# Main products that read their sign columns in four interleaved lanes

## What was changed

A main product now walks the 512 stored sign columns in four lanes: it takes four columns, leaves out twelve, takes four, and so on to the end of the 512, and then starts again four columns on. The signs are stored in SBUF in the order that makes the columns come out in PSUM as before; the host lays out the weight so. The idle products behind the last result are now twenty with 256 columns and eight with 512, all in plain order.

```diff
+LANES = 4
+RUN = 4
...
-                    done = nc.tensor.matmul(main[n % 2][:, :], halves[odd][:, k, half, :],
-                                            signs[:, n, k, :],
+                    done = nc.tensor.matmul(main[n % 2][:, :].rearrange("p (l a s) -> p l a s", l=LANES, s=RUN),
+                                            halves[odd][:, k, half, :],
+                                            signs[:, n, k, :].rearrange("p (a l s) -> p l a s", l=LANES, s=RUN),
                                             start=(m % MM == 0), stop=(m % MM == MM - 1))
...
             flat = signs[:, 0, 0, :]
-            for line, times in ((flat, 3),
-                                (flat.rearrange("p (a l s) -> p l a s", l=4, s=4), 9),
-                                (flat.rearrange("p (a l s) -> p l a s", l=2, s=4), 7)):
-                shape = list(line.shape)
-                to = ring[0][:, :] if len(shape) == 2 else \
-                    ring[0][:, :].rearrange("p (l a s) -> p l a s", l=shape[1], a=shape[2])
+            for width, times in ((NW // 2, 20), (NW, 8)):
                 for _ in range(times):
-                    nc.tensor.matmul(to, halves[1][:, 0, 0, :], line, start=True, stop=True)
+                    nc.tensor.matmul(ring[0][:, 0:width], halves[1][:, 0, 0, :], flat[:, 0:width],
+                                     start=True, stop=True)
...
+    ffn_wT = a["L0_ffn_weight"].T.reshape(H, -1, LANES, NW // LANES // RUN, RUN).transpose(0, 1, 3, 2, 4)
...
-        "ffn_wT": a["L0_ffn_weight"].T,
+        "ffn_wT": ffn_wT.reshape(H, -1),
```

## What the kernel has to compute

```python
out = jnp.einsum('boi,bih->boh', agg_w, x) + agg_b[:, :, None]
...
routing = jax.nn.softmax(router_logits.astype(jnp.float32), axis=1).astype(x.dtype)
in_scale = routing @ in_channel_scale
out_scale = routing @ out_channel_scale
wb = ste_sign(weight)
out = xf * in_scale @ wb.T * out_scale + bias
...
x = x + _L0_ffn_ref(_L0_cond_ref(x, cond_128, ...), ...)
```

## Baseline

| what | value |
|---|---|
| time, median of three runs | 1163.87 us |
| time of the profiled execution | 1162.18 us |
| its span | 1160.3 us |
| granted TensorE clock, mean | 1.0 of full speed |
| TensorE matmul busy | 1152.3 us, 99% |
| TensorE weight load busy (overlaps the matmuls) | 947.8 us, 82% |
| VectorE busy | 581.1 us, 50% |
| ScalarE busy | 210.7 us, 18% |
| GpSimd busy | 172.6 us, 15% |

### Profiler output for the unedited kernel

The page is one execution under the profiler, slowest core; times in us unless marked ns, Lnnn a source line. Parts: engine busy times, 40 slices in busy tenths (PEclk is TensorE's granted clock), DMA queues, the critical chain, the costliest instruction groups (busy, mean ns, idle before and its releaser), DMA issues.

```text
span 1160.3 us, 19273 instructions
## 1 busy us (share of the span) xinstructions
PE 1152.3 (99%) x7003; PEld 947.8 (82%) x7003; DVE 581.1 (50%) x1401; ACT 210.7 (18%) x426; POOL 172.6 (15%) x158
## 2 busy tenths in 40 slices
PE   7999999999999999999999999999999999999999
PEld 6778888888888888888888888888888888888887
DVE  5545555445555455554455554455544556544541
ACT  4831111110111111111111111101111111111010
POOL 3311011110111110111100111101111101111010
DMA  9931211211211112112112121122121121121200
GB/s 335 390 109 55 76 56 56 74 50 61 75 56 56 56 54 75 63 50 75 55 56 75 56 56 66 45 75 70 53 65 56 54 75 56 56 72 50 65 37 37
DMA packets 50560, 88.55 MB, mean 76 GB/s; under 512 B 4945, under 2 KB 9201, under 8 KB 50417
## 3 DMA queue, kind: packets, MB, share of 16 engines
q1 hardware_dynamic: 50352, 88.26, 22.3%
q10 hardware_dynamic: 192, 0.08, 0.0%
HBM read 54.75 MB, written 33.57 MB: 76 GB/s over the span
## 4 chain that ended last, share of the span: by engine, by line
PE 97%; ACT 2%; DVE 0%; issue 0%; POOL 0%; ACTq 0%; POOLq 0%
PE main L533 80%; PE ring L424 10%; PE small L435 3%; PE ring L460 2%; ACT signs L304 2%; PE ring L469 1%; PE small L442 1%; PE main L477 0%; PE ring L566 0%; ACT halves L310 0%; PE small L446 0%; ACT L350 0%; PE ring L493 0%; DVE halves L607 0%; ACT exps L322 0%
## 5 line engine op out<-in xcount | busy, mean ns | idle before, releaser
L533 PE MATMUL main<-signs,halves 128*128 128x512 f32 x4096 | 961.7, 393 | 2.2 <-ACT signs L304 1.1
L533 PEld LDWEIGHTS main<-signs,halves 128*128 128x128 f32 x4096 | 760.0, 188 | 162.7 <-ACT signs L304 4.7
L270 POOL TENSOR_TENSOR xs<-xs,bias_rows 128x512 f32<-128x512 f32 x128 | 161.0, 1287 | 923.2 <-PE ring L424 908.3
L649 DVE TENSOR_TENSOR results<-main,out_scale 128x512 f32<-128x512 f32 x128 | 88.2, 689 | 309.4 <-PE main L533 211.3
L601 DVE TENSOR_TENSOR y<-ring,bias_y 128x512 f32<-128x512 f32 x128 | 88.4, 692 | 204.0 <-PE ring L424 201.1
L424 PEld LDWEIGHTS ring<-mixed,xs 128*128 128x128 f32 x1024 | 119.7, 192 | 2.5 <-issue 0.2
L424 PE MATMUL ring<-mixed,xs 128*128 128x128 f32 x1024 | 120.2, 275 | 0.0
L310 ACT ACTIVATE halves<-y 128x512 fp32r<-128x512 f32 x128 | 79.9, 633 | 172.9 <-DVE y L612 172.9
L318 ACT ACTIVATE gate_parts<-small 128x128 f32<-128x128 f32 x32 | 8.8, 276 | 562.7 <-PE small L435 562.7
L653 DVE TENSOR_TENSOR results<-results,xs 128x512 f32<-128x512 f32 x128 | 101.3, 791 | 13.3
L607 DVE TENSOR_TENSOR halves<-y,halves 128x512 fp32r<-128x512 f32 x128 | 88.0, 688 | 13.4 <-ACT halves L310 7.3
(11 more groups left out here) (73 smaller groups left out, 158.2 us busy)
## 6 DMA issues: line engine op xcount, KB each, us to landing
xs<-in_x SPq DMA_DIRECT2D x128, 256.0 KB, 3.1
out<-results SPq DMA_DIRECT2D x128, 256.0 KB, 2.5
w_loaded<-in_ffn_wT SPq DMA_DIRECT2D x16, 1024.0 KB, 9.1
bias_y<-bias_table SPq DMA_DIRECT2D x30, 64.0 KB, 3.6
bias_rows<-in_ffn_bias SPq DMA_DIRECT2D x1, 1024.0 KB, 13.1
out_scale<-in_scales SPq DMA_DIRECT2D x1, 512.0 KB, 5.0
mix_w<-in_mixT SPq DMA_DIRECT2D x1, 512.0 KB, 5.8
mlp_in<-in_mlp SPq DMA_DIRECT2D x1, 217.0 KB, 2.5
```

The costliest lines, as they stand in the source:

```text
L270: nc.gpsimd.tensor_tensor(xs[odd][:, columns(n)], xs[odd][:, columns(n)], bias_rows[:, columns(n)], ALU.add).then_inc(x_biased, 1)
L533: done = nc.tensor.matmul(main[n % 2][:, :], halves[odd][:, k, half, :], signs[:, n, k, :], start=(m % MM == 0), stop=(m % MM == MM - 1))
L649: nc.vector.tensor_tensor(results[n % 2][:, :], main[n % 2][:, :], out_scale[:, columns(n)], ALU.mult).then_inc(scaled, 1)
```

## On the chip

| | before | after |
|---|---|---|
| time, median of five runs each | 1163.37 us (1162.54 to 1164.04) | 1157.99 us (1156.83 to 1159.44) |
| time of the profiled execution | 1162.18 us | 1159.44 us |
| its span | 1160.3 us | 1157.6 us |
| TensorE matmul busy | 1152.3 us | 1149.9 us |
| granted TensorE clock, mean | 1.0 | 0.997 |

What follows compares the result with a forecast made beforehand. The prediction took TensorE to bound the kernel, so that the interval between products decides. About 0.7 ns saved on each of 4,096 products, 2.9 us, with the tail left out, gave 1161.0 us, between 1154 and 1166.

Steps and rivals of the forecast that it cites:

- the booked 2.9 us: Main products: about 0.7 ns saved on each of 4,096 intervals by reading in four lanes, 2.9 us in all.
- What bounds the kernel: Whole kernel: TensorE bounds it, main products being 80% of the chain of waits, with 2.2 us idle before them.
- The interval of 228.4 ns between main products: Quiet stretch of batch work: time from one main product to the next, (18.43 - 0.39) / 79 = 228.4 ns.
- Over 4,096 products 1.0 ns is 4.1 us, the most I would book: All main products: upper limit of the gain, from idle four-lane intervals seeming about 1 ns shorter; 4.1 us.
- The idle products behind the last result: Kernel's tail: twenty half and eight full products take 4.1 us against 4.3, or up to 1.3 us more; left out.
- The way to a slower end: Mid-kernel: scattered reads collide more with other engines' SBUF accesses; at 230 ns, 6.6 us more, 1170.5 us; slower had chance 0.15.

## Looking back

### Why the prediction was right in time and wrong in its reason

Predicted were 1161.0 us, between 1154 and 1166, and faster with a chance of 0.48. Measured were 1157.99 us against 1163.37, a ratio of 0.9953 (0.9941 to 0.9966). Direction and range held; the booked 2.9 us were about half of the measured 5.4. The 2.9 were booked for a gain of every product, which wasn't there, and a gain that the sum didn't have took its place: that the time fell into the range was luck.

**The main cause.** Reading the sign columns in four lanes doesn't make a settled product cheaper: 42 products out of the middle of a long stretch take 9.68 us in both kernels, 226.6 ns each. It makes the first products behind an interruption cheaper. Other TensorE work interrupts the main products four times per batch; behind such an interruption the plain order needs two to six intervals of up to 236 ns before it settles, while four lanes start with intervals like 223 and 219. The 30 products around the four restarts gain 148.6 of the 156.8 ns per batch, and 32 batches of 156.8 ns are 5.0 of the 5.4 us. With four lanes only for the 32 products around the restarts those places gained 124 ns per batch; the switch back to the plain order cost 47 of them, and the kernel took 1161.41 us. With four more interruptions per batch in both kernels each new restart was 24 ns cheaper in four lanes, and the difference between the kernels grew to 10.7 us.

**What bounds the kernel: right.** TensorE does, with 2.1 us of idle time before 4,096 main products, and what their intervals lost, 5.57 us in the traces, agrees with the 5.4 us by the medians.

**The interval of 228.4 ns between main products: misread.** It was the mean over a whole stretch of 80 products, and held the restart at its head. The settled interval is 226.7 ns. What the 79 intervals hold above it is 139 ns: 110 in the first, of 337 ns, which four lanes lower by 4 alone, and 29 in the next six, which four lanes lower by 43.

**"Over 4,096 products 1.0 ns is 4.1 us, the most I would book": the step that failed.** The prediction took 226.3 ns for four lanes from eight idle intervals behind plain products, 1.0 ns less than plain, and carried about 0.7 of it over to all main products. Those eight were a way in, not a settled state: by their starts they are 229, 226, 236, 225, 219, 230, 224 and 221 ns, the last ones already in the cycle of 218, 230, 224 and 221 ns that the order takes up behind settled plain products. In the kernel, entered from an interruption, it goes round in another cycle whose mean is 226.7, in 29 of the 31 batches behind the first. So the gain of the settled products was next to nothing in place of 2.9 us, and a gain at the restarts, which the sum didn't have, came to 148.6 ns a batch, 4.8 us.

**The idle products behind the last result: right.** The prediction put twenty of 256 columns and eight of 512 at 4.1 us, or up to 1.3 us more than before if each half one waits for its weight load. They took 4.39 us to the end of the last, against 4.49 before; the half ones are 117 to 120 ns apart, so they don't wait out a weight load of 0.19 us.

**The way to a slower end: not seen.** It was that scattered reads collide with the work of the other engines, at the 230 ns of two lanes. Two lanes cost 233 ns settled with the other engines idle, so that is the order's own price; and four lanes take the same cycles in mid-kernel as in the idle products.

What stays open is the mechanism: why this order starts more cheaply behind an interruption. That the reads of both operands play a part is shown: with the moving columns read from one address a product takes 219 ns, and with the weight columns read from one address the plain one goes from 226.7 to 231.

### What to carry to other kernels

Divide a row of products into its first ones behind an interruption and its settled ones before judging an order or a size; a mean over the whole stretch mixes two costs that a change can move apart. A micro-measurement of a few products shows the way in as much as the settled state, and what precedes them decides both: let it run until the intervals repeat, and enter it as the kernel does. Where TensorE is interrupted at fixed places, a better way back in was worth 22 to 52 ns each here, and mixing orders can be better than any one of them: plain at the restarts and four lanes between them took 1155.83 us.

### What the runs showed of the hardware that was not expected

- One order of reading has more than one repeating pattern of intervals. Four lanes settle at 226.7 ns in a cycle of seven or at 223.3 ns in a cycle of four. Behind plain products it was the cycle of four, behind an interruption mostly that of seven; with four more interruptions per batch one stretch took the cycle of four in two batches of three. With the plain order at the restarts and four lanes between them the kernel took 1155.83 us, ratio 0.9939 (0.9927 to 0.9951).
- Two lanes settle at 233 ns and eight at 247, where plain and four take 227, with runs of four columns in each. The Trainium skill, SBUF — State Buffer, section "Door 1: The DMA port swizzle (why `[64,N]` ≈ `[32,N]`)", says that SBUF has lines of 16 bytes, that consecutive accesses to one line keep full bandwidth, and that one can stride for free as far as four fp32 values, by which runs of four would cost no more than the plain order. Four lanes agree with that in the settled mean, two and eight lanes don't: 233 and 247 ns.
- The weights of the next product bear on the interval of this one: 64 weight columns in place of 128 gave 230 ns plain and 224 in four lanes, and 128 read from one address 231 and 224. The Trainium skill, TensorE: Matmul & The Clock Gate, section "Step-by-step: what each phase is for", says that TensorE reads moving columns and weights through two independent ports and that loading the next weights takes no read bandwidth from the running product. The runs don't bear out that a load leaves the product's interval alone: the place of the weights moved the plain one from 226.7 to 231 ns. What the two share isn't shown.
- The Trainium skill, TensorE: Matmul & The Clock Gate, section "Back-to-back issue gap", gives N / 2.4 + 2.5 ns as the isolated gap from product to product, by which an estimate for 512 columns is 215.8 ns, and about 131 ns for 512 columns in a stream of weight loads and products. Here, in such a stream at a granted clock of 1.00, the settled interval was 226.7, and 219 where all columns came from one address; the measurement decides.
- In the profiled execution of the kernel after, the granted clock was 0.50, the 1.2 GHz level, between 24 and 28 us, and the first main product began at 29.21 us; in that of the kernel before the clock was 1.00 there, and it began at 26.22 us. Executions of one kernel differ in this: the mean clock of the kernel before was 1.0 in some runs and 0.997 in others, and so was that of the kernel after.
